# The last tile of a chained matrix product, taken as separate products with the low and the high parts

## What was changed

Of the last tile (n = 32, t = 10) the 11 instructions of 256 columns become 22 of 128 columns: first 11 with the low parts, which write the low columns of the tile's own bank and then signal a new semaphore `low_done`, then 11 with the high parts, which write another bank and signal `mm_done`. Each of the two passes loads the same 11 blocks of `a_t` as weights. `third_of_low` of this tile waits for `low_done` alone, `third_of_high` for `mm_done`, and it reads the other bank.

```diff
+        def high_sum(n):
+            return (sums_of(n) if n < 3 * T - 1 else bank[bank_of(3 * T + 1)])[:, 0:F]
...
             def third_of_low(t):
 
                 n = 2 * T + t
-                dve.wait_ge(mm_done, n + 1)
+                dve.wait_ge(low_done if t == T - 1 else mm_done, 1 if t == T - 1 else n + 1)
...
                 dve.wait_ge(part_ready, t + 1)
-                nc.vector.scalar_tensor_tensor(y_sb[:, t, :], sums_of(n)[:, 0:F], 1.0 / 3.0, t_sb[:, n % SLOTS, :],
+                if t == T - 1:
+                    dve.wait_ge(mm_done, n + 1)
+                nc.vector.scalar_tensor_tensor(y_sb[:, t, :], high_sum(n), 1.0 / 3.0, t_sb[:, n % SLOTS, :],
...
+                if n == 3 * T - 1:
+                    pe.wait_ge(sum_ready, n - 5)
+                    for h in (1, 0):
+                        for s in range(T):
+                            mm = nc.tensor.matmul(high_sum(n) if h == 0 else ps[:, F:2 * F], a_t[:, t, s, :], v[p][:, s, h, :],
+                                                  start=(s == 0), stop=(s == T - 1))
+                        mm.then_inc(mm_done if h == 0 else low_done, 1)
+                    continue
```

More of the change, by code:

```diff
@@ L164, in gnn_resnorm @@
         at_turned, at_ready = map(sem, ("at_turned", "at_ready"))
-        mm_done, part_ready, sum_ready, high_ready, low_ready = map(
-            sem, ("mm_done", "part_ready", "sum_ready", "high_ready", "low_ready"))
+        low_done, mm_done, part_ready, sum_ready, high_ready, low_ready = map(
+            sem, ("low_done", "mm_done", "part_ready", "sum_ready", "high_ready", "low_ready"))
         lowsum_act, lowsum_dve, lowall_ready, flag_done, flag_ready = map(
```

## The computation

```python
# x: (1354, 128) f32, adj: (1354, 1354) f32 of zeros and ones, W1..W3: (128, 128) f32
A2 = A @ A
A3 = A2 @ A
f1 = A @ x @ W1
f2 = A2 @ x @ W2
f3 = A3 @ x @ W3
g = (f1 + f2 + f3) / 3.0
x = x + g
m = mean(x, axis=-1); v = var(x, axis=-1)
out = (x - m) / sqrt(v + 1e-5)
```

## Baseline

| | |
|---|---|
| median of 3 runs | 66.77 us (66.55 to 66.85) |
| the profiled execution: its own time | 66.58 us |
| its span in the profile | 64.8 us |
| PE matmul busy | 58.3 us (90%), 452 instructions |
| PE weight load busy | 53.9 us (83%), 452 instructions |
| DVE (VectorE) busy | 51.0 us (79%), 116 instructions |
| ACT (ScalarE) busy | 37.2 us (57%), 75 instructions |
| POOL (GpSimd) busy | 22.8 us (35%), 46 instructions |

### One profiled run, no edit

How to read it: one execution, slowest core, us unless ns; L and a number is a source line. 1 busy time by engine, 2 the same in 40 slices (tenths; PEclk the granted TensorE clock), 3 DMA queues, 4 the chain that set the end, 5 groups by cost and what they waited for, 6 DMA issues and landing times.

```text
span 64.8 us, 1314 instructions
## 1 busy us (share of the span) xinstructions
PE 58.3 (90%) x452; PEld 53.9 (83%) x452; DVE 51.0 (79%) x116; ACT 37.2 (57%) x75; POOL 22.8 (35%) x46
## 2 busy tenths in 40 slices
PE   2999999999999999999999999999999999999000
PEld 0335897999899999999999999999999999899000
DVE  3750949999999799999776968399978788878930
ACT  0620068485888958888923999289956861221200
POOL 4703002900221122221250102877403557646630
PEclk9999999999999999999999999999999999999995
DMA  0799999999999999100000000000000000330704
GB/s 0 238 267 294 326 364 322 373 373 333 332 379 373 374 372 340 36 0 10 0 5 0 0 0 0 0 0 0 10 0 0 0 0 4 77 81 0 172 15 95
DMA packets 9403, 9.01 MB, mean 139 GB/s; under 512 B 1128, under 2 KB 9364, under 8 KB 9396
## 3 DMA queue, kind: packets, MB, share of 16 engines
q1 hardware_dynamic: 4596, 4.51, 22.4%
q10 hardware_dynamic: 4544, 4.20, 20.7%
q0 software_dynamic: 256, 0.21, 1.1%
HBM read 8.22 MB, written 0.69 MB: 138 GB/s over the span
## 4 chain that ended last, share of the span: by engine, by line
PE 58%; DVE 22%; ACT 7%; issue 5%; POOL 2%; POOLq 1%
PE bank L606 46%; PE bank L557 7%; DVE a_turned L412 5%; DVE stats L484 4%; ACT std L366 4%; DVE y_sb L479 3%; DVE moments L488 3%; DVE a_turned L416 2%; DVE rstd L459 2%; PE bank L566 2%; ACT a_t L301 2%; PE bank L592 2%; PE bank L573 2%; DVE v_even L422 1%; POOL y_sb L289 1%
## 5 line engine op out<-in xcount | busy, mean ns | idle before, releaser
L606 PE MATMUL bank<-v_even,a_t 128*128 128x256 f32 x242 | 31.9, 286 | 0.4 <-ACT a_t L307 0.3
L606 PEld LDWEIGHTS bank<-v_even,a_t 128*128 128x128 f32 x242 | 29.8, 191 | 1.2 <-ACT a_t L307 0.5
L606 PE MATMUL bank<-v_odd,a_t 128*128 128x256 f32 x121 | 16.6, 285 | 0.0
L606 PEld LDWEIGHTS bank<-v_odd,a_t 128*128 128x128 f32 x121 | 15.3, 192 | 0.0
L416 DVE STREAM_TRANSPOSE a_turned<-a_nat 128x1408 f32<-128x1408 f32 x9 | 14.6, 1625 | 0.4 <-DMA a_nat<-in_adj_dram 0.4
L301 ACT ACTIVATE a_t<-a_turned 128x1408 fp32r<-128x1408 f32 x9 | 12.4, 1381 | 3.5 <-DVE a_turned L416 3.5
L285 POOL TENSOR_TENSOR v_odd<-u_sb,v_odd 128x128 fp32r<-128x128 f32 x11 | 5.1, 462 | 17.9 <-ACT v_odd L349 17.9
L440 DVE TENSOR_REDUCE u_sb<-bank 128x128 f32<-128x256 f32 x22 | 8.5, 407 | 3.5 <-PE bank L606 3.5
L289 POOL TENSOR_SCALAR y_sb<-y_sb,moments,rstd 128x128 f32<-128x128 f32 x9 | 7.1, 794 | 6.6 <-DVE rstd L459 6.6
L314 ACT ACTIVATE low_out<-a_nat 128x704 bf16<-128x704 uint16 x12 | 9.4, 782 | 0.2
L445 DVE TENSOR_REDUCE low_sum<-a_nat 128x1 f32<-128x704 uint16 x10 | 8.4, 876 | 0.0
(11 more groups left out here) (37 smaller groups left out, 39.4 us busy)
## 6 DMA issues: line engine op xcount, KB each, us to landing
a_nat<-in_adj_dram SPq DMA_DIRECT2D x18, 176.0 KB, 8.8
a_nat<-in_adj_dram ACTq DMA_DIRECT2D x9, 176.0 KB, 8.2
a_nat<-in_adj_dram ACTq DMA_DIRECT2D x9, 149.0 KB, 9.4
a_nat<-in_adj_dram SPq DMA_DIRECT2D x4, 132.0 KB, 11.3
x_sb<-in_x_dram SPq DMA_DIRECT2D x2, 176.0 KB, 3.3
a_nat<-in_adj_dram ACTq DMA_DIRECT2D x2, 132.0 KB, 7.5
out_dram<-y_sb SPq DMA_DIRECT2D x4, 64.0 KB, 1.7
out_dram<-y_sb ACTq DMA_DIRECT2D x4, 64.0 KB, 1.9
```

What stands on the lines that cost most here:

```text
L606: mm = nc.tensor.matmul(ps, a_t[:, t, s, :], v[p][:, s, :, :].rearrange("p h f -> p (h f)"), start=(p == 2 and s == 0), stop=(s == T - 1), ...
```

## Forecast, written ahead of the run

TensorE's 22 narrow products, spaced by weight loads, were to end near 61.25 us, delaying VectorE's high sums from 60.5 to about 61.3 and everything behind them: 66.77 + 0.8 = 67.6 us, range 66.9 to 68.8.

## Measured

The edit cost 1.2% of the run time.

The changed kernel takes 67.5 us (median of 4 runs) against 66.67 us (median of 4) for the kernel before: a ratio of 1.0116, 95% interval 1.0085 to 1.0146, or 0.6 to 1.0 us more. The forecast was 67.6 us.

The account below looks back on a forecast made before the run.

Parts of the forecast that it names:

- the load, and not the moving columns, sets the distance: TensorE, last tile: the weight load spaces 128-column products, so halving columns hardly shrinks their distance, 0.115 to 0.12 us.
- sums which come sooner are worth nothing: End of kernel: VectorE, busy with tile 9, can't take up tile 10's low sums before 60.19 us.
- sums which come later cost in full: End of kernel: high sums, read at 60.50 us, carry statistics, root, normalising and last stores; predicted 0.8 us later.
- The two other ways: Alternatives for the last tile's narrow products: no slowdown at 66.8 us, or a dearer case at about 69.6 us.
- products spaced by their moving columns: Last tile: about 0.067 us each, all 22 in 1.5 us, time stays 66.8 us; within half a per cent 0.15.
- a narrow product that costs as much as a whole f32 product: Last tile: two instructions or 0.225 us each, last starts at 63.2, time about 69.6 us; no separate chance given.

## Review

### Why the prediction was right

**The main cause.** The last tile's 11 products of 256 moving columns became 22 of 128, and each of them loads 128 weight columns. The distance of such products is set by the load of their weights, as the two runs below show, and it is hardly shorter for half the moving columns: 0.112 us against 0.119. So the tile takes TensorE 22 x 0.112 = 2.5 us in place of 11 x 0.119 = 1.3; over the last three tiles the trace shows 5.31 us in place of 4.22, 1.1 us more. Some 0.4 us of it were hidden, because TensorE used to be done 0.46 us before VectorE read the high sums, and because the low sums were ready in time. The rest, 0.73 us in the trace, is a new wait of VectorE, and everything up to the last store moved with it; the time rose from 66.67 to 67.5 us.

**That the load, and not the moving columns, sets the distance** was argued ahead from single loads (191 ns for f32 against 144 for bf16) and from f32 instructions of 128 columns 0.113 us apart. Both were weak evidence. A 128-column instruction could have stood at 0.113 us for its own columns. And those instructions belong to another kind of product: `w_sb` and `x_t` are plain f32, and one product of theirs is two instructions, while `a_t` and `v` are of the type float32r, which the trace also writes as f32, with one instruction for each product. That both kinds of instruction stand the same distance apart was not known ahead. Two runs settled it. With 64 of the 128 weight columns (half of the tile's rows left out), and everything else as it is, the distance fell to 0.063 us and the kernel took 66.77 us, a ratio of 1.0001 to the kernel before. With 64 of the 128 moving columns the distance stayed at 0.112 us and the kernel took 67.40 us. A weight column is also a row of the result, so these runs can't part the load from a cost per result row; the load's own duration, 135 ns for 64 columns against 192 for 128, speaks for the load. Nor do they tell whether the 0.063 us are still the load of 64 columns or already the moving of 128.

The Trainium skill, page "TensorE: Matmul & The Clock Gate", section "LDWEIGHTS (loading the stationary operand)", states a load of P/1.2 ns for P columns, an estimate of 107 ns for 128 and 53 for 64. The measured 112 and 63 ns agree to about 10 ns. The same page of the Trainium skill gives, in its section "Back-to-back issue gap", about 81 ns for a sustained stream of loads and matmuls with 128 moving columns. The products here stood 112 ns apart, and for them the measurement decides.

**That sums which come sooner are worth nothing** held. In the kernel before VectorE takes up the last low sums 0.10 us behind the moments of tile 9 (the statistics that it finishes just ahead of them). With the last tile cut to 6 of 11 steps TensorE was done 0.6 us sooner against those moments, and the time stayed at 66.61 us (ratio 0.9989, 0.9965 to 1.0013). The low pass of the change, which comes a little sooner than the whole tile used to, had nothing to gain there.

**That sums which come later cost in full** held too: 1.84 us from the high sums to the last store, before and after.

**The size.** The forecast took 0.118 us for a narrow product, and so put TensorE's end at 61.25 us and the high sums at 61.3 in place of 60.5, 0.8 us later. Measured were 0.112 us for a product; with the moments of tile 9 laid at the 60.09 us that they had in the kernel before, TensorE ends at 61.12 and the high sums are read at 61.23, 0.73 us later. The products were taken as a little too slow and VectorE's pick-up behind them as too quick (0.05 us, measured 0.11); the two partly cancel, which was luck, but both are small. The measured times show 0.8 us (0.6 to 1.0).

**The two other ways** did not come about. One was products spaced by their moving columns, at 0.067 us, and no slowdown; the forecast gives no working for the 0.067. A distance near it, 0.063 us, and no slowdown are what the run with half the weight columns shows, so that way would have been right had the load been half as long. The other was a narrow product that costs as much as a whole f32 product, 0.225 us; that is twice what was measured. Its 69.6 us is added up a little short: the last product would end at 63.5 us, 3.0 us after 60.5, which makes 69.8.

**What the early signal gave back.** When the low sums had to wait for both passes the kernel took 67.92 us, 0.4 us more than the change, and in the trace the high sums came 0.27 us later. So the separate signal is worth some 0.3 to 0.4 us, and the loss of 0.8 us is what stays of the split's cost with it in place.

### What to carry to other kernels

Count a stream of products by its weight loads as well as by its moving columns: where the load is the longer part, cutting each product into two of half the moving columns comes close to doubling the time of the stretch, here from 1.3 to 2.5 us. Before a tile is split so that its consumer can start sooner, check whether the consumer is waiting at all: here a producer that was 0.6 us earlier changed nothing, while one that was later cost in full. Two small runs, half the weight columns and half the moving columns, tell which of the two sets the pace.

### What the runs showed of the hardware

- All of this is at a granted clock of 1.00 (2.4 GHz). The distance of float32r products with 128 weight columns was 0.112 us with 64 and with 128 moving columns, and 0.119 us with 256: four times the columns for 6% more time.
- With 64 weight columns and 128 moving columns it was 0.063 us, and the load's record took 135 ns in place of 192. So the record of a load is longer than the distance that it causes.
- Plain f32 products of 128 columns took two instructions each, whose loads also took 192 ns and which stood 0.113 us apart; a float32r product took one.
- VectorE read the high sums 0.11 us behind the modelled end of the last product.
